# A graph-network kernel in which ScalarE, not TensorE, writes each node's own term into the accumulation bank

**Profiler page.** One profiled execution on the slowest core, in us unless ns is written; L12 is line 12 of the kernel. 1 busy time (PEld: TensorE's weight loads), 2 busy tenths in 40 slices (PEclk: granted clock), 3 DMA queues, 4 the chain that ended last, 5 costly groups with the idle time before them and its releaser, 6 DMA issues.

```text
span 587.4 us, 18983 instructions
## 1 busy us (share of the span) xinstructions
PE 526.6 (90%) x5253; PEld 397.7 (68%) x5284; DVE 531.2 (90%) x2150; ACT 479.0 (82%) x1986; POOL 265.4 (45%) x320
## 2 busy tenths in 40 slices
PE   0499999999999999999999999999999999999940
PEld 0276777777777777777777777777777777777730
DVE  4447999999999999999999999999999999999972
ACT  0479888989888889898888898988888989888731
POOL 3022344554444445544444455444444554444542
PEclk9999999999999999999999999999999999999975
DMA  2011112111111211111111111111112111110110
GB/s 85 9 46 46 29 39 55 55 39 40 40 45 54 54 54 53 36 43 38 44 54 54 54 54 36 43 37 45 54 54 54 54 36 45 36 44 28 29 37 21
DMA packets 36350, 25.97 MB, mean 44 GB/s; under 512 B 2649, under 2 KB 36322, under 8 KB 36322
## 3 DMA queue, kind: packets, MB, share of 16 engines
q1 hardware_dynamic: 36322, 25.64, 15.0%
HBM read 21.43 MB, written 4.19 MB: 44 GB/s over the span
## 4 chain that ended last, share of the span: by engine, by line
PE 50%; ACT 32%; issue 10%; POOL 3%; DVE 2%; ACTq 1%; DMA 1%; SPq 0%; POOLq 0%; DVEq 0%
PE pre L455 15%; ACT squares L568 12%; PE pre L445 8%; PE tab_ps L359 6%; PE rich_ps L416 5%; ACT signs L608 4%; PE pre L463 3%; ACT mask_t L511 3%; ACT squares L622 3%; ACT upd L638 3%; PE turn_ps L492 2%; PE turn_ps L490 2%; ACT rank_r L521 2%; PE turn_ps L346 1%; ACT sel_t L553 1%
## 5 line engine op out<-in xcount | busy, mean ns | idle before, releaser
L655 POOL TENSOR_TENSOR rstd<-var,minus_half 128x4 f32<-128x4 f32 (+1 forms) x128 | 127.7, 997 | 261.0 <-ACT var L572 239.5
L455 PEld LDWEIGHTS pre<-tab,onehot 128*128 128x128 bf16 x2880 | 172.8, 98 | 27.1 <-issue 0.6
L455 PE MATMUL pre<-tab,onehot 128*128 128x128 bf16 x2880 | 182.9, 220 | 0.0
L568 ACT ACTIVATE squares<-pre 128x128 bf16<-128x128 f32 x480 | 127.2, 286 | 32.1 <-PE pre L455 28.3
L844 DVE SCALAR_TENSOR_TENSOR pre<-pre,rstd,g1o 128x128 f32<-128x128 f32 x480 | 136.2, 350 | 1.9 <-issue 1.9
L568 ACT ACTIVATION_READ_ACCUMULATOR squares<-pre 128x1 f32 x480 | 103.9, 217 | 0.0
L868 DVE SCALAR_TENSOR_TENSOR agg<-msg,wgt,agg 128x128 f32<-128x128 f32 x320 | 91.4, 343 | 0.0
L445 PE MATMUL pre<-tab,ident 128*128 128x512 bf16 x288 | 79.4, 385 | 1.3 <-ACT msg L578 1.3
L578 ACT ACTIVATE msg<-pre 128x512 f32<-128x512 f32 (+1 forms) x128 | 73.5, 574 | 0.0
L828 DVE TENSOR_SCALAR onehot<-rank_t 128x512 bf16<-128x512 bf16 x192 | 61.2, 360 | 0.0
L463 PE MATMUL pre<-bias_rows,ones 3*128 3x512 bf16 (+1 forms) x128 | 47.5, 371 | 0.4 <-DVE pre L844 0.4
(11 more groups left out here) (163 smaller groups left out, 1084.8 us busy)
## 6 DMA issues: line engine op xcount, KB each, us to landing
adj_sb<-in_adj SPq DMA_DIRECT2D x32, 256.0 KB, 2.7
xt_sb<-in_xt SPq DMA_DIRECT2D x32, 128.0 KB, 2.1
xt_late<-in_xt SPq DMA_DIRECT2D x32, 128.0 KB, 2.1
x_sb<-in_x SPq DMA_DIRECT2D x32, 128.0 KB, 2.1
out<-y SPq DMA_DIRECT2D x32, 128.0 KB, 1.9
w<-in_L_gnn_W SPq DMA_DIRECT2D x2, 128.0 KB
g1b<-in_L_gnn_g SPq DMA_DIRECT2D x1, 64.0 KB
g2b<-in_L_gnn_g SPq DMA_DIRECT2D x1, 64.0 KB
```

Of the source, the lines that this page charges most:

```text
L455: last = pe.matmul(pre[T.bank][:, q, :], pick, tab[:, G.par, part, jb, 0:O], start=False, stop=(jb == NH - 1 and part == 2), skip_group_ch ...
L568: last = nc.scalar.activation(squares[:, T.buf, q, :], pre[T.bank][:, q, :], ACT.Square, accum_out=ssq[:, T.buf, q:q + 1])
L655: pool.tensor_tensor(rstd[:, T.buf, 0:kn], var1[:, T.buf, 0:kn], minus_half[:, 0:kn], ALU.pow).then_inc(rstd_done, 1)
```

**Starting point.**

| what | value |
|---|---|
| median of 3 runs | 589.34 us |
| profiled execution | 589.14 us, of which the span is 587.4 us |
| busy in the span: DVE, PE, ACT, POOL | 531.2, 526.6, 479.0, 265.4 us |
| DVE busy from 60 to 560 us | 486.76 of 500 us |
| `pre<-tab,ident` on PE (L445) | 288 products of 128x512, 79.4 us busy |
| `agg_r<-msg,wgt_r` on DVE (L865), 18 times | first starts at 210.9 us, last at 496.1 us |
| chain that ended last, by engine | PE 50%, ACT 32%, issue 10%, POOL 3%, DVE 2% |

**Task.**

```python
m_j = einsum('bnd,do->bno', x, W1[:D])
m_i = einsum('bnd,do->bno', x, W1[D:])          # the node's own part
pre = m_j[:, None, :, :] + m_i[:, :, None, :] + b1
msg = gelu(layernorm(pre, g1, be1))
agg = einsum('bijo,bij->bio', msg, adjacency)
upd = layernorm(concat([x, agg], -1) @ W2 + b2, g2, be2)
out = layernorm(x + upd)
```

**Change tried.** The table `tab` is cut to its `m_j` half, and the own part is kept in f32 in `own`. For steps 0 to 2, ACT copies `own` into the bank before the one-hot products; step 3 uses two f32 products of `sel32` and `own` in place of six bf16 ones. Bias products take 128 rows. POOL's residual is cut in three parts, each behind a count of DVE's accumulations, and DVE's work at the end of a graph is interleaved otherwise.

```diff
-        tab = sb("tab", [P, 2, 3, NH, 2 * O], bf16)
+        tab = sb("tab", [P, 2, 3, NH, O], bf16)
+        own = sb("own", [P, 2, NH, O])
@@ gather
-            wait(pe, gelu_done, T.s - T.bank_back + 1)
             if T.levels is None:
+                wait(pe, gelu_done, T.s - T.bank_back + 1)
+                pe.wait_ge(sel32_done, G.n)
                 for h in range(NH):
-                    for part in range(3):
-                        pe.matmul(pre[T.bank][:, 0:T.kn, :], sel[:, G.par, h, :],
-                                  tab[:, G.par, part, h, O:2 * O].unsqueeze(1).to_broadcast([P, T.kn, O]),
-                                  start=(h == 0 and part == 0), stop=False, skip_group_check=True)
+                    pe.matmul(pre[T.bank][:, 0:T.kn, :], sel32[:, G.par, h, :], own[:, G.par, h, :].unsqueeze(1).to_broadcast([P, T.kn, O]),
+                              start=(h == 0), stop=False, skip_group_check=True)
             else:
-                for part in range(3):
-                    pe.matmul(pre[T.bank][:, :, :].rearrange("p (k h) o -> p k h o", h=NH), ident[:, :],
-                              tab[:, G.par, part, :, O:2 * O].unsqueeze(1).to_broadcast([P, 2, NH, O]),
-                              start=(part == 0), stop=False, skip_group_check=True)
+                pe.wait_ge(seed_done, (S - 1) * (G.n - 1) + T.bank + 1)
@@ shift (and the other two bias products in the same way)
-            pe.matmul(pre[T.bank][:, 0:T.kn, :], ones[0:PARTS, :], bias_rows[:, 2, :].unsqueeze(1).to_broadcast([PARTS, T.kn, O]),
+            pe.matmul(pre[T.bank][:, 0:T.kn, :], ones[:, :], bias_rows[:, 2, :].unsqueeze(1).to_broadcast([P, T.kn, O]),
@@ table_hi
-            nc.scalar.copy(tab[:, G.par, 0], tab_ps[:, :, :]).then_inc(hi_done, 1)
+            nc.scalar.copy(own[:, G.par], tab_ps[:, :, O:2 * O]).then_inc(own_done, 1)
+            nc.scalar.copy(tab[:, G.par, 0], tab_ps[:, :, 0:O]).then_inc(hi_done, 1)
@@ new
+        def seed(G, T):
+            nc.scalar.wait_ge(bits_set, 1)
+            nc.scalar.wait_ge(own_done, G.n)
+            wait(nc.scalar, gelu_done, T.s - T.bank_back + 1)
+            nc.scalar.copy(pre[T.bank][:, :, :].rearrange("p (k h) o -> p k h o", h=NH),
+                           own[:, G.par].unsqueeze(1).to_broadcast([P, 2, NH, O])).then_inc(seed_done, 1)
@@ residual
-            pool.wait_ge(updn_done, G.n)
...
+            wait(pool, acc_done, at)
+            if part == 0:
+                pool.wait_ge(updn_done, G.n)
...
@@ act_graph
+                if i in (0, 1) and there(g, c + 1):
+                    see_range(graph(g, c + 1), i)
+                if i == 3 and there(g, c + 1):
+                    copy_sel(graph(g, c + 1))
+                if there(g, c, i + 1) and i + 1 != S - 1:
+                    seed(*step(g, c, i + 1))
                 if there(g, c, i):
                     square(step(g, c, i)[1])
...
@@ pool_graph
+                if i == 0 and there(g, c - 3):
+                    residual(graph(g, c - 3), 1, accs_before(g, c, i))
+                if i == 1 and there(g, c - 3):
+                    residual(graph(g, c - 3), 2, accs_before(g, c, i))
...
+                if i == 3 and there(g, c - 2):
+                    residual(graph(g, c - 2), 0, accs_before(g, c, i))
...
-                if i == 3 and there(g, c - 2):
-                    residual(graph(g, c - 2))
@@ accs_before(g, c, i): the count when DVE has accumulated all of the step five before
+            if not there(g, c, i - 5):
+                return B * KTOT
+            T = step(g, c, i - 5)[1]
+            return T.a + T.kn
@@ dve_graph: step 3's weights and accumulations in turns; the last normalization one graph later
+            for q in range(RICH_SLOTS):
+                if there(g, c):
+                    rich_weight(graph(g, c), q, KTOT * (2 * g + c - 1))
+                if there(g, c - 1):
+                    G, T = step(g, c, -1)
+                    acc_slot(G, T, q, G.n - 1)
@@ start of PE: three banks are written once
+            for bank in range(S - 1):
+                last = pe.matmul(pre[bank][:, :, :], ident[:, :], ones[:, :].unsqueeze(1).to_broadcast([P, 4, O]), start=True, stop=True)
+            last.then_inc(bits_set, 1)
```

More of the change, by code:

```diff
@@ L105, in gnn_kernel @@
         w2c = sb("w2c", [P, 2, O])
[L107 to L110, removed]
+        bias = sb("bias", [P, 3, O])
+        bias_sum = sb("bias_sum", [P, 2])
+        bias_part = sb("bias_part", [P, PARTS, 3, O], bf16)
+        bias_rows = sb("bias_rows", [P, 3, O], bf16)
         g1b = sb("g1b", [P, O])
@@ L157, in gnn_kernel @@
         sel = sb("sel", [P, 2, NH, P], bf16)
-        sel32 = sb("sel32", [P, NH, P])
+        sel32 = sb("sel32", [P, 2, NH, P])
         sel_t = sb("sel_t", [P, 2, NH, P])
@@ L228, in gnn_kernel @@
         tab_psd = sem("tab_psd")
+        own_done = sem("own_done")
+        bits_set = sem("bits_set")
+        seed_done = sem("seed_done")
         hi_done = sem("hi_done")
@@ L354, in table_product @@
             wait(nc.tensor, code_done, codes)
-            nc.tensor.matmul(tab_ps[:, :, O:2 * O], ones[0:PARTS, :], bias_rows[:, 0, :].unsqueeze(1).to_broadcast([PARTS, NH, O]),
+            nc.tensor.matmul(tab_ps[:, :, O:2 * O], ones[:, :], bias_rows[:, 0, :].unsqueeze(1).to_broadcast([P, NH, O]),
                              start=True, stop=False, skip_group_check=True)
@@ L365, in table_less @@
             nc.tensor.wait_ge(taken, G.n)
-            nc.tensor.matmul(tab_ps[:, :, :].rearrange("p h o -> p (h o)"), minus_ident[:, :],
-                             tab[:, G.par, part].rearrange("p h o -> p (h o)"), start=False, stop=True, skip_group_check=True).then_inc(done, 1)
+            nc.tensor.matmul(tab_ps[:, :, 0:O], minus_ident[:, :], tab[:, G.par, part], start=False, stop=True, skip_group_check=True).then_inc(done, 1)
         def degrees(G):
@@ L415, in rich_products @@
             for h in range(NH):
-                last = pe.matmul(rich_ps[:, 1, :], sel32[:, h, :], adj_sb[:, G.par, h, :], start=(h == 0), stop=(h == NH - 1))
+                last = pe.matmul(rich_ps[:, 1, :], sel32[:, G.par, h, :], adj_sb[:, G.par, h, :], start=(h == 0), stop=(h == NH - 1))
             last.then_inc(adjr_psd, 1)
@@ L469, in gen_gather @@
             nc.tensor.wait_ge(tab_done, G.n)
[L470 to L474, removed]
+            nc.tensor.wait_ge(seed_done, T.s - B + 1)
             for q in range(T.kn):
@@ L497, in update_product @@
             nc.tensor.wait_ge(late_in[G.par], 16 * G.m)
-            nc.tensor.matmul(end_ps[:, 1, :, :], ones[0:PARTS, :], bias_rows[:, 1, :].unsqueeze(1).to_broadcast([PARTS, NH, O]),
+            nc.tensor.matmul(end_ps[:, 1, :, :], ones[:, :], bias_rows[:, 1, :].unsqueeze(1).to_broadcast([P, NH, O]),
                              start=True, stop=False, skip_group_check=True)
@@ L537, in copy_sel @@
             nc.scalar.wait_ge(sel_done, G.n)
-            wait(nc.scalar, adjr_psd, G.n - 1)
-            nc.scalar.copy(sel32[:, :, :], sel[:, G.par]).then_inc(sel32_done, 1)
+            wait(nc.scalar, pre_done, S * (G.n - 2))
+            nc.scalar.copy(sel32[:, G.par], sel[:, G.par]).then_inc(sel32_done, 1)
         def copy_rich(G):
@@ L557, in table_hi, with gen_seed @@
             wait(nc.scalar, pre_done, s_free)
-            nc.scalar.copy(tab[:, G.par, 0], tab_ps[:, :, :]).then_inc(hi_done, 1)
+            nc.scalar.copy(own[:, G.par], tab_ps[:, :, O:2 * O]).then_inc(own_done, 1)
+            nc.scalar.copy(tab[:, G.par, 0], tab_ps[:, :, 0:O]).then_inc(hi_done, 1)
         def table_rest(G, part, left, done):
             nc.scalar.wait_ge(left, G.n)
-            nc.scalar.copy(tab[:, G.par, part], tab_ps[:, :, :]).then_inc(done, 1)
+            nc.scalar.copy(tab[:, G.par, part], tab_ps[:, :, 0:O]).then_inc(done, 1)
+        def seed(G, T):
[4 more added lines that the diff above has]
+                           own[:, G.par].unsqueeze(1).to_broadcast([P, 2, NH, O])).then_inc(seed_done, 1)
+        def gen_seed(G, T):
+            nc.scalar.wait_ge(own_done, G.n)
+            wait(nc.scalar, gelu_done, T.s - T.bank_back + 1)
+            nc.scalar.copy(pre[T.bank][:, :, :], own[:, G.par, T.h, :].unsqueeze(1).to_broadcast([P, T.kn, O])).then_inc(seed_done, 1)
         def square(T):
@@ L635, in update_norm @@
             act.wait_ge(rstd2_done, G.n)
-            wait(act, y_steps, 3 * (G.n - 1))
+            wait(act, y_steps, 3 * (G.n - 1) - 2)
             for h in range(NH):
@@ L661, in rstd_update, with residual @@
             pool.tensor_tensor(rstd2[:, :], veps[:, :], minus_half[:, 0:NH], ALU.pow).then_inc(rstd2_done, 1)
-        def residual(G):
+        def residual(G, part, at=0):
             pool = nc.gpsimd
@@ L667, in wide @@
                 return v[:, :].unsqueeze(1).to_broadcast([P, NH, O])
-            pool.wait_ge(updn_done, G.n)
[L669 to L675, removed]
+            wait(pool, acc_done, at)
+            if part == 0:
```

(83 more changed lines are left out.)

**Predicted.** ACT was to bind: 15.2 us of work plus 1.25, plus 0.1 of waits, gives 16.5 to 16.55 us a graph, 0.25 less, about 8 us over 32 graphs; predicted 580.5 us, range 569 to 592.

**After the run.** The kernel now needs 4.9% less time.

The changed kernel takes 559.89 us (median of 4 runs, 559.01 to 561.6) against 589.17 us: the ratio is 0.951, 95% interval 0.948 to 0.953.

A forecast was written before the change was run, and what follows sets the result against it.

The forecast's parts named there:

- the sum for ACT: ACT per graph: 15.2 us own work plus 1.25 added is 16.45, plus 0.1 of waits, so 16.5 to 16.55 us.
- PE stops binding, ACT then binds: Pace of a graph: PE drops to near 15 us, DVE to near 15.6, and ACT sets 16.5 to 16.55 us.
- ACT's own work is 15.2 us: ACT before the change: the 16.78 us graph less 1.6 us waiting for PE leaves 15.2 us of work.
- Net +1.05 us, with 0.2 us of semaphore waits: ACT per graph: three seeds (1.45 us) and own-part copy (0.26), less 3 x 0.22 saved, plus perhaps 0.2 of waits.
- I leave 0.1 us of waits: ACT's waits for PE shrink from 1.6 us a graph to 0.1, as seeds and range tests precede the squares.
- PE loses nine products at 0.28 us, about 2.3 us: PE per graph: nine identity products go, about 2.3 us; step 3's f32 products add some 0.4 us.
- The wider bias rows stream the same columns: PE's bias products: the wider rows stream the same columns; no time was given for them.
- POOL's residual, timed by DVE's steps, gives DVE 1.6 us back: DVE beside POOL's residual: stretching costs about 1.6 us a graph; most comes back, leaving DVE near 15.6 us.
- The way to the other side: ACT's waits for PE stay at 1 us: graph 17.45 us, kernel about 610; chance of slower by over 0.2%: 0.20.
- Start and drain: The kernel's time outside the steady graphs: stays within 1 us.

**Why the prediction was wrong.**

**The main cause.** Before the change PE set the pace: it was busy for 16.2 of the 16.78 us of a graph, and ACT stood idle for 1.9 us of it, mostly behind PE's products. DVE was as busy (16.38 us) but did not set the pace: with the bias products alone on 128 rows and DVE's program untouched, a graph took 16.03 us and DVE was busy for 15.79. The change took 2.05 us off PE in a graph (16.19 to 14.14) by two of its parts, the own part on ACT and the bias products on 128 rows, and gave ACT 0.8 us more. The pace then is ACT's: busy for 15.66 of 15.82 us. All four kernels that wrote the own part by ACT, whether with the residual in one piece, with DVE's and POOL's programs of before, or with 3-row bias products, took 15.82 to 15.85 us for a graph. With neither of the two parts that relieve PE, but all the rest of the change, the kernel took 583.15 us; with the bias rows alone of the two it took 549.65 us, and with the own part on ACT alone of the two 561.04 us. So 23.3 of the 29.3 us hang on the relief of PE, and with the rest of the change in place either part suffices for it. How much of the gain is due to the new order of ACT's and PE's programs is less clear: alone in the kernel before it gave 12.5 us, by taking idle time off PE, and the bias rows alone gave 18.6 us. No run has the own part on ACT without the new order.

**The step that failed** is the sum for ACT. The prediction took 15.2 us of own work, 1.25 us more by the change and 0.1 us of waits; the runs showed 14.87, 0.79 and 0.16 us. The mechanism held, and its terms were mis-sized.

**Point by point.**

- "PE stops binding, ACT then binds": right. PE's waits for ACT replaced ACT's waits for PE.
- "ACT's own work is 15.2 us" was the first step that failed. I subtracted the two listed waits (1.6 us in a graph) from the time of a graph. The busy time of the stretch says 14.87 us: ACT was idle for 1.91 us. The waits view did not list the other 0.3 us.
- "Net +1.05 us, with 0.2 us of semaphore waits" was the second: ACT's busy time rose by 0.79 us. The copies cost slightly more than was said: from start to start 0.51 to 0.52 us for each of the three into the bank, against 0.48, and 0.26 for the one of the own part; the table saved its 0.6 us. That makes some 1.16 us, and the rest came back elsewhere. An instruction that another follows at once occupies ACT for 0.1 us or so less than its duration (a 256-wide copy lasts 0.38 us and its successor starts 0.26 us after it). Before, two gelus in a graph stood ahead of a wait and occupied it for their whole duration, as this one:

```profile
318.32 0.61 ACT L578 ACTIVATE msg<-pre 128x512 f32<-128x512 f32 x1
319.70 0.28 ACT L568 ACTIVATE squares<-pre 128x128 bf16<-128x128 f32 x1 [0.76 <-PE pre L455]
```

  Counted from each start to the next start, or to its own end if that came first, a 512-wide gelu occupied ACT for 0.56 us on the mean of the stretch from 100 to 500 us before, and for 0.48 after; with three in a graph that is 0.23 us. The instruction for the variance (`var`) went from 0.235 to 0.204 us in the same way, 0.09 us in a graph. The semaphore waits of the copies into the bank cost nothing that shows.
- "I leave 0.1 us of waits": 0.16 us was measured. Together: 14.87 + 0.79 + 0.16 = 15.82, against the 15.2 + 1.25 + 0.1 of the prediction. These 0.7 us in each of 32 graphs are 23 us, somewhat more than the miss of 20.6.
- "PE loses nine products at 0.28 us, about 2.3 us": nine times 0.28 is 2.5, and in the kernel before they stood 0.22 us from start to start, so they held PE for 1.95 us. With 3-row bias products kept, the own part on ACT took 1.37 us off PE in a graph (16.19 to 14.82). That PE no longer bound did not depend on this.
- "The wider bias rows stream the same columns", and so were left out of the sum: wrong, though it did not make the miss, as PE no longer bound. The products do last the same (379 against 384 ns), but 128 rows alone in the kernel before took 1.24 us off PE in a graph and 18.6 us off the time. The cost showed at the neighbours: in their starts, and in the first f32 product behind a bias product (two of them took 0.49 us where they took 0.38 behind 128 rows), not in the duration of the bias products. It also meant that the gain was to be had without ACT: with the identity products kept the changed kernel took 549.65 us, 10.2 us less.
- "POOL's residual, timed by DVE's steps, gives DVE 1.6 us back", to near 15.6 us: wrong, though DVE did come to 15.74. The operations that stretch cost 8.30 us in a graph before and 7.94 after. The first accumulation of `agg_r` went from 744 to 283 ns, but the last normalization from 337 to 508 and the accumulations of `agg` from 343 to 392. With the residual in one run again the kernel took 558.58 us, no more than with the change; and with DVE's and POOL's programs as before, but PE relieved, DVE came to 15.58 us. That its busy time landed near the forecast was luck.
- The way to the other side, that ACT's waits for PE stay: it did not come, and ACT's waits for PE are gone from the list; PE has 1.68 us of a graph to spare, and ACT does the range test and the copy before it turns to the squares.

The Trainium skill, SBUF — State Buffer, section "Who interferes with whom", has GpSimd and VectorE share one port pair that whoever starts first holds for its instruction. By that rule a moved POOL operation only meets another DVE operation, unless that one has at most one input in SBUF and is in none of the two-port modes, and the trace agrees: scaling the bank, with one input in PSUM and one in SBUF, took 351 ns before and 346 after, and the operations that stretched have their inputs in SBUF.

**Start and drain.** 29.3 us were won, while 32 x 0.96 us makes 30.7, so start and drain took 1.4 us back, where the prediction had them within 1 us. The bias vectors are now broadcast to 128 partitions, and DVE's first instruction waits for its inputs until 11.99 us, where before it waited until 8.41; the kernel before with 128 rows alone has that as well (11.38 us).

**What to carry to other kernels.**

Before moving work from a full engine to another, look at the starts of the full engine's instructions and not only at their durations: six products of an odd shape cost this PE 1.2 us in a graph without one of them being long, and in the changed kernel to make them like their neighbours was worth 33.5 us without the move, and the move 22.1 us without them. For a nearly full engine the work that it must do is its busy time over a steady stretch, not the time less the listed waits, and even the busy time holds a little that goes when the waits go (0.3 us here). And of two engines that disturb each other, the one's stretched operations can only be judged by the sum over all that stretch, since moving the other often moves the stretch.

**What the runs showed of the hardware.**

Between products of 128 rows, PE loaded the weights of a product before that product started, while the one ahead ran (load at 304.82, the product ahead from 304.82 for 0.27 us, its own product at 304.93). Next to a bias product of 3 rows neither load came early: its own and that of the product behind it are both recorded at the start of their own product (320.12 and 320.33). Against 128 rows that cost 0.1 us ahead of the product, and behind it 0.1 us for 3x512 and 0.2 us for 3x256 products. The Trainium skill, TensorE: Matmul & The Clock Gate, section "LDWEIGHTS (loading the stationary operand)", has the load take a time set by the columns and not by the rows; the loads agree (0.09 us at 3 rows, 0.10 at 128). A later section of that page, "The mechanism", has loads overlap running products only where their row groups differ. Here loads of full height overlapped full-height products, and the measurement decides; at the change between 3 rows and 128 the loads came only with their own product. Which row groups a product of 3 rows takes, the traces do not show.

Open is whether 4, 32 or 64 rows would do as well as 128, and why the rest of the change, GpSimd's and VectorE's new programs above all, costs 6.3 us where PE is full.
